# Eight of sixteen rotation products of w_down moved from the token blocks to the gap before the feed-forward part

**Profiler page.** How to read it: one execution, slowest core, us unless ns; L and a number is a source line. 1 busy time by engine, 2 the same in 40 slices (tenths; PEclk the granted TensorE clock), 3 DMA queues, 4 the chain that set the end, 5 groups by cost and what they waited for, 6 DMA issues and landing times. The chain is left out here.

```text
span 394.2 us, 5883 instructions; the slowest of 8 cores (387.8 to 394.2 us)
## 1 busy us (share of the span) xinstructions
PE 334.0 (85%) x2060; PEld 271.6 (69%) x2060; DVE 272.3 (69%) x461; ACT 198.1 (50%) x368; POOL 149.7 (38%) x203
## 2 busy tenths in 40 slices
PE   1568799999999999999858699757593799999994
PEld 1457577777777677777746597444572689999993
DVE  2479986899699956994996732999765446444324
ACT  2355555458534665348732737443052276566531
POOL 3357253103321203103843724755104058555640
PEclk9969999999999999999996879878588699999999
DMA  7993340070020304208300133000085126553201
GB/s 196 320 315 123 107 85 1 0 229 38 1 108 9 99 0 153 63 0 88 127 0 0 23 106 123 6 2 2 2 252 201 53 81 222 179 164 127 59 0 53
DMA packets 19716, 36.65 MB, mean 93 GB/s; under 512 B 4456, under 2 KB 6248, under 8 KB 18664
## 3 DMA queue, kind: packets, MB, share of 16 engines
q1 hardware_dynamic: 17288, 34.42, 27.4%
q0 software_dynamic: 2400, 1.87, 3.5%
HBM read 32.67 MB, written 4.92 MB: 95 GB/s over the span
## 5 line engine op out<-in xcount | busy, mean ns | idle before, releaser
L1068 PE MATMUL pj<-xt_hi,w_hi 128*128 128x256 f32 (+4 forms) x240 | 92.5, 386 | 14.3 <-ACT dt_heads L665 6.7
L1070 PE MATMUL pj<-xt_hi,w_lo 128*128 128x256 f32 (+4 forms) x240 | 83.3, 347 | 0.0
L1069 PE MATMUL pj<-xt_lo,w_hi 128*128 128x256 f32 (+4 forms) x240 | 83.2, 347 | 0.0
L1068 PEld LDWEIGHTS pj<-xt_hi,w_hi 128*128 128x128 f32 (+1 forms) x240 | 47.1, 196 | 24.4 <-issue 14.9
L627 ACT ACTIVATE raw<-pj 128x512 f32<-128x512 f32 (+1 forms) x46 | 23.4, 509 | 61.0 <-PE pj L1070 60.8
L1069 PEld LDWEIGHTS pj<-xt_lo,w_hi 128*128 128x128 f32 (+1 forms) x240 | 47.3, 197 | 8.7 <-issue 4.2
L1070 PEld LDWEIGHTS pj<-xt_hi,w_lo 128*128 128x128 f32 (+1 forms) x240 | 47.1, 196 | 5.8
L839 DVE SCALAR_TENSOR_TENSOR even_blocks<-raw,scan_vectors,even_blocks 128x256 f32<-128x256 f32 (+1 forms) x84 | 47.4, 625 | 0.2
L472 POOL COPY halo<-raw 128x3 f32<-128x3 f32 x46 | 12.5, 273 | 75.1 <-ACT odd_blocks L628 46.3
L839 DVE SCALAR_TENSOR_TENSOR odd_blocks<-raw,scan_vectors,odd_blocks 128x512 f32<-128x512 f32 x54 | 38.4, 771 | 0.6 <-ACT odd_blocks L628 0.5
L1640 PE MATMUL gu_ps<-xt_hi,gu_w_hi 128*128 128x256 f32 x128 | 36.3, 283 | 0.9 <-DVE xt_lo L1564 0.9
(11 more groups left out here) (232 smaller groups left out, 746.0 us busy)
## 6 DMA issues: line engine op xcount, KB each, us to landing
gu_w_raw<-in_w_gate SPq DMA_DIRECT2D x16, 256.0 KB, 3.1
gu_w_raw<-in_w_up SPq DMA_DIRECT2D x16, 256.0 KB, 4.0
dn_w_raw<-rotated_dram SPq DMA_DIRECT2D x16, 256.0 KB, 2.7
u_tiles<-in_u SPq DMA_DIRECT2D x3, 1024.0 KB, 10.7
odd_blocks<-in_w_in SPq DMA_DIRECT2D x10, 256.0 KB, 9.9
z<-in_w_down SPq DMA_DIRECT2D x2, 1024.0 KB, 10.1
rotated_dram<-z SPq DMA_DIRECT2D x2, 1024.0 KB, 6.3
odd_blocks<-in_w_out SPq DMA_DIRECT2D x2, 1024.0 KB, 8.3
```

Source lines behind the costliest of these rows:

```text
L1068: nc.tensor.matmul(dst, w_hi[:, n, k, 0:m], hi[:, k], start=(k == 0), stop=False)
L1069: nc.tensor.matmul(dst, w_hi[:, n, k, 0:m], lo[:, k], start=False, stop=False)
L1070: ins = nc.tensor.matmul(dst, w_lo[:, n, k, 0:m], hi[:, k], start=False, stop=(k == KD - 1))
```

**Starting point.**

| | before |
|---|---|
| median of 3 runs | 401.11 us (397.61 to 411.41) |
| profiled execution, its own time | 395.99 us |
| its span (slowest core, core 4) | 394.2 us |
| spans of the cores | 387.8 to 394.2 us |
| mean granted TensorE clock of core 4 | 0.931 |
| PE busy | 334.0 us (85%) |
| DVE, ACT, POOL busy | 272.3, 198.1, 149.7 us |

**Reference program.**

```
x = u + mamba(layernorm(u))       # in-projection, causal conv, chunked scan, gate, RMS norm, out-projection
x = x + ffn(layernorm(x))
# ffn:
x  = fwht(x * SU_ug) / SCALE
h  = silu(x @ W_gate.T * s_g) * (x @ W_up.T * s_u)      # INTER = 2048
x  = fwht(h * SU_dp) / SCALE                            # Walsh-Hadamard over 2048
out = x @ W_down.T * (Wscale_dp * SCALE)                # HIDDEN = 512
```

**Change tried.** Eight slices stay in the blocks, in two chunks of four at eight of the former places. The other eight are loaded into the free blocks of `odd_blocks` at the start of the out phase, multiplied on TensorE behind the out-projection into the two `gu_ps` banks, copied back by ScalarE, stored to `rotated_dram`, and read back as before once the stores have landed. VectorE's residual add waits on the same semaphore as the new loads.

```diff
-ROT_CHUNKS = 4
-ROT_ROWS = NI // ROT_CHUNKS
+ROT_CHUNKS = 2
+ROT_ROWS = 4
+EARLY = ROT_CHUNKS * ROT_ROWS
+LATE = NI - EARLY
-ROT_SLOTS = {(1, i): n for n, i in enumerate((1, 3, 5, 7, 9))}
-ROT_SLOTS |= {(2, i): 5 + n for n, i in enumerate((1, 3, 5, 7, 9))}
-ROT_SLOTS |= {(3, i): 10 + n for n, i in enumerate((1, 3, 5, 7, 9))}
-ROT_SLOTS |= {(4, 1): 15}
+ROT_SLOTS = {slot: n for n, slot in enumerate([(1, i) for i in (1, 3, 5, 7, 9)] + [(2, i) for i in (1, 5, 9)])}
...
@@ scan phase, SyncE
-            load_rot(2)
             load_u(3)
             store_rot(0)
             load_u(4)
-            sp.wait_ge(rot_out, 16)
-            load_rot(3)
             store_rot(1)
             sp.wait_ge(xnt_ps, KD * NBK)
             load_z(0)
-            sp.wait_ge(rot_out, 16 * 2)
-            store_rot(2)
-            sp.wait_ge(rot_out, 16 * 3)
             load_z(1)
-            store_rot(3)
...
@@ out phase, SyncE
-            for e in range(GU_RAW):
+            wd, ro = (w.rearrange("(p b) c -> p b c", b=NI) for w in (w_down, rotd))
+            for e in range(2):
                 load_gu(sp, e)
+            for n in range(LATE):
+                sp.dma_start(spare[:, n, :], wd[:, EARLY + n, :]).then_inc(residual_and_late_in, 16)
+            for e in range(2, GU_RAW):
+                load_gu(sp, e)
+            sp.wait_ge(residual_and_late_in, 16 * (1 + LATE))
+            for n in range(LATE):
+                sp.wait_ge(late_done, n + 1)
+                sp.dma_start(ro[:, EARLY + n, :], spare[:, n, :]).then_inc(stored, 16)
+            sp.wait_ge(stored, 16 * LATE)
             for n in range(DN_RAW):
                 load_dn(sp, n)
...
@@ out phase, ScalarE
             high_weights(0)
             high_weights(1)
+            for n in range(LATE):
+                act.wait_ge(late_ps, n + 1)
+                nc.scalar.activation(spare[:, n, :], gu_ps[n % 2][:], ACT.Copy).then_inc(late_done, 1)
...
@@ out phase, VectorE
-            dve.wait_ge(x1_in, 16)
+            dve.wait_ge(residual_and_late_in, 16 * (1 + LATE))
...
@@ out phase, TensorE, behind the out-projection
+            pe.wait_ge(residual_and_late_in, 16 * (1 + LATE))
+            for n in range(LATE):
+                if n >= 2:
+                    pe.wait_ge(late_done, n - 1)
+                nc.tensor.matmul(gu_ps[n % 2][:], tile_had[:], spare[:, n, :], start=True, stop=True).then_inc(late_ps, 1)
             pe.wait_ge(xn_done, OT)
...
             def gate_up(e):
+                if e == 0:
+                    pe.wait_ge(late_done, LATE)
```

More of the change, by code:

```diff
@@ L83 @@
 GU_RAW, DN_RAW = 6, 3
-ROT_CHUNKS = 4
-ROT_ROWS = NI // ROT_CHUNKS
+ROT_CHUNKS = 2
+ROT_ROWS = 4
+EARLY = ROT_CHUNKS * ROT_ROWS
+LATE = NI - EARLY
 LOW = P // NI
-ROT_SLOTS = {(1, i): n for n, i in enumerate((1, 3, 5, 7, 9))}
-ROT_SLOTS |= {(2, i): 5 + n for n, i in enumerate((1, 3, 5, 7, 9))}
-ROT_SLOTS |= {(3, i): 10 + n for n, i in enumerate((1, 3, 5, 7, 9))}
-ROT_SLOTS |= {(4, 1): 15}
-assert len(ROT_SLOTS) == NI
+ROT_SLOTS = {slot: n for n, slot in enumerate([(1, i) for i in (1, 3, 5, 7, 9)] + [(2, i) for i in (1, 5, 9)])}
+assert len(ROT_SLOTS) == EARLY
 def r32(ap):
@@ L133, in build @@
         had32 = sb("had32", [P, P])
+        tile_had = sb("tile_hadamard", [P, P])
         fv_in = outer.enter_context(nc.semaphore("ffn_vectors_in"))
-        scan_phase(nc, a, ident, x1, y, z, spare, w_hi, w_lo, xt_hi, xt_lo, fv, had32, fv_in, csd, csg, rotd)
+        scan_phase(nc, a, ident, x1, y, z, spare, w_hi, w_lo, xt_hi, xt_lo, fv, had32, tile_had, fv_in, csd, csg, rotd)
         gu_raw = sb("gu_w_raw", [P, GU_RAW, 2, KD, P])
@@ L147, in load_dn @@
             sp.dma_start(dn_raw[:, n % DN_RAW], rotd[n * P:(n + 1) * P, :]).then_inc(dn_in[n % DN_RAW], 16)
-        out_phase(nc, a, ident, x1, y, z, spare, w_hi, w_lo, xt_hi, xt_lo, fv, had32, gu_raw, dn_raw, gu_in, dn_in,
-                  load_gu, load_dn, out)
+        out_phase(nc, a, ident, x1, y, z, spare, w_hi, w_lo, xt_hi, xt_lo, fv, had32, tile_had, gu_raw, dn_raw, gu_in,
+                  dn_in, load_gu, load_dn, a["w_down"], rotd, out)
 def own_slot(n):
@@ L161, in out_slot, with scan_phase @@
     return own_slot(TI + t if t < free else t - free)
-def scan_phase(nc, a, ident, x1, y, z, spare, w_hi, w_lo, xt_hi, xt_lo, fv, had32, fv_in, csd, csg, rotd):
+def scan_phase(nc, a, ident, x1, y, z, spare, w_hi, w_lo, xt_hi, xt_lo, fv, had32, tile_had, fv_in, csd, csg, rotd):
     with ExitStack() as ctx:
@@ L234, in scan_phase @@
         rot_mem = sb("rotated", [P, TI, OWN])
-        rot = [m[:].rearrange("p t c -> p (t c)").rearrange("p (b c) -> p b c", c=DM) for m in (z, rot_mem, y, z)]
+        rot = [m[:].rearrange("p t c -> p (t c)").rearrange("p (b c) -> p b c", c=DM) for m in (z, rot_mem)]
         assert ROT_ROWS * DM == TI * OWN
@@ L238, in scan_phase @@
         signed_low = sb("signed_low", [P, LOW])
-        tile_had = sb("tile_hadamard", [P, P])
         dr = rot_mem[:].rearrange("p t c -> p (t c)").bitcast(BF16).rearrange("p (k r c) -> p k r c", k=2, r=GRP)
@@ L293, in scan_phase @@
         skip_ready, skip_added = sem("skip_ready"), sem("skip_added")
-        rot_in, rot_out = [sem(f"rot_in{i}") for i in range(3)], sem("rot_out")
+        rot_in, rot_out = [sem(f"rot_in{i}") for i in range(ROT_CHUNKS)], sem("rot_out")
         tile_had_ready, rot_ps, rot_done = sem("tile_had_ready"), sem("rot_ps"), sem("rot_done")
@@ L366, in load_rot @@
             def load_rot(c):
-                sp.dma_start(rot[c], wd[:, c * ROT_ROWS:(c + 1) * ROT_ROWS]).then_inc(rot_in[c % 3], 16)
+                sp.dma_start(rot[c], wd[:, c * ROT_ROWS:(c + 1) * ROT_ROWS]).then_inc(rot_in[c], 16)
             def store_rot(c):
@@ L1059, in rotate @@
                     c = n // ROT_ROWS
-                    pe.wait_ge(rot_in[c % 3], 16 * (c // 3 + 1))
+                    pe.wait_ge(rot_in[c], 16)
                 if n:
@@ L1221, in _ @@
             pe.wait_ge(setup, SETUP)
-            pe.wait_ge(rot_done, NI)
+            pe.wait_ge(rot_done, EARLY)
             pe.wait_ge(ee_ready, 1)
@@ L1303, in _, with out_phase @@
                     differences(j + 1)
-def out_phase(nc, a, ident, x1, y, z, spare, w_hi, w_lo, xt_hi, xt_lo, fv, had32, gu_raw, dn_raw, gu_in, dn_in,
-              load_gu, load_dn, out):
+def out_phase(nc, a, ident, x1, y, z, spare, w_hi, w_lo, xt_hi, xt_lo, fv, had32, tile_had, gu_raw, dn_raw, gu_in,
+              dn_in, load_gu, load_dn, w_down, rotd, out):
     with ExitStack() as ctx:
@@ L1353, in out_phase @@
         o_ps, n_ps = dn_ps, hr_ps[1]
-        ones_set, x1_in, squared = sem("ones_set"), sem("x1_in"), sem("squared")
+        ones_set, residual_and_late_in, squared = sem("ones_set"), sem("residual_and_late_in"), sem("squared")
         hi_done, lo_done, sq_summed = sem("hi_done"), sem("lo_done"), sem("sq_summed")
@@ L1366, in out_phase @@
         root_step = sem("root_step")
+        late_ps, late_done = sem("late_ps"), sem("late_done")
         block = ctx.enter_context(nc.Block())
@@ L1375, in _ @@
         def _(sp):
-            sp.dma_start(x1[:], a["u"][TOK0[NBK]:].rearrange("(t p) d -> p t d", p=P)).then_inc(x1_in, 16)
-            for e in range(GU_RAW):
+            sp.dma_start(x1[:], a["u"][TOK0[NBK]:].rearrange("(t p) d -> p t d", p=P)).then_inc(residual_and_late_in, 16)
+            wd, ro = (w.rearrange("(p b) c -> p b c", b=NI) for w in (w_down, rotd))
+            for e in range(2):
                 load_gu(sp, e)
+            for n in range(LATE):
[7 more added lines that the diff above has]
+            sp.wait_ge(stored, 16 * LATE)
             for n in range(DN_RAW):
@@ L1393, in _ @@
                 sp.dma_start(outv[:, i, :], ffn[:, i, :]).then_inc(stored, 16)
-            sp.wait_ge(stored, 16 * OT)
+            sp.wait_ge(stored, 16 * (LATE + OT))
         @block.gpsimd
```

**Estimate beforehand.** TensorE was taken to set the pace in the token blocks. The terms summed as 401.1 - 6 + 1.3 + 1 - 1 = 396.4 us, stated as 395.5 because the base includes a high run; 8 in 10 between 390 and 401.

**Outcome.** The kernel now needs 1.5% less time.

| | before | changed |
|---|---|---|
| first comparison, median | 400.78 us (4 runs, 397.61 to 411.41) | 393.57 us (4 runs, 392.08 to 395.51) |
| ratio, 95% interval | | 0.9854, 0.9816 to 0.9891 |
| second comparison, median | 396.42 us (11 runs, 395.07 to 415.7) | 392.93 us (6 runs, 391.58 to 394.72) |
| ratio, 95% interval | | 0.9922, 0.9896 to 0.9948 |
| span of the profiled execution | 394.2 us | 393.7 us, and 391.1 us in the second comparison |

The ratios leave disturbed runs out, such as those of 411.41 and 415.7 us. The change is faster both times, by 1.5% and by 0.8%. Both profiled executions of the changed kernel are needed, because the first has a stretch of lower clock that the second lacks.

A forecast was written before the change was run, and what follows sets the result against it.

The forecast's parts named there:

- The reason given for a smaller gain in the blocks: Token blocks: VectorE, nearly full in one stretch, might make TensorE wait, cutting the estimated 7 us to 6 us.
- the terms behind the blocks: After the out-projection: 1.3 us for products outlasting the idle gap, 1 us for late loads, 1 us back from the clock.
- TensorE's time in full blocks: Token blocks: TensorE sets the pace without idle time, so eight products taken out free at most 8.2 us.
- The size: Token blocks: eight products removed free an estimated 7 us, counted as 6 us gained.
- The hole behind the out-projection: Between out-projection and transposes: eight products of about 1 us fill 6.93 us of idle TensorE, exceeding it by at most 1.3.
- The wait for the loads: Residual add: 3.5 MB at 250 GB/s takes 14 us, landing about when the out-projection ends; 1 us added.
- The clock kept up: Hadamard products: TensorE no longer idles before them, so a granted clock above the earlier mean 0.67 gives back 1 us.
- The way to the slower side: Behind the out-projection: loads 3 us late, products at half clock, blocks give only 4 us: 409 us; over 2% slower 0.06.

**Why the prediction was right or wrong.**

The forecast was 395.5 us within 390 to 401, most likely inside 2%, from 6 us gained in the token blocks and 1.3 paid back behind them. Measured were 393.57 us against 400.78, and in a second comparison 392.93 against 396.42. The direction, the main mechanism and the range held. The reason given for a smaller gain in the blocks did not hold, the terms behind the blocks were mis-sized, and two kinds of lower clock were not foreseen. That 395.5 lies so near is partly luck: it starts from 401.1 us, while the same kernel later ran at about 396, and an estimate that was too dear for the gap behind the out-projection made up for part of what was too cheap elsewhere.

- **Main cause: TensorE's time in full blocks. Shown.** The forecast was that eight products out of a queue without idle time free about their own time. With the products out of the blocks and nothing put into the gap the kernel took 391.57 us against 395.99, 4.4 us less. With all of them left in their places and only these eight cut to 4 columns, loads, copies and stores as before, it took 392.37, 3.6 us less.
- **The size: 6 us was too much; the out phase of the slowest core starts 4.9 us earlier.** This step failed in its reason. The forecast put the products at 7 us and took 1 us off because VectorE, nearly full, might make TensorE wait. Six of the products gave 5.2 us inside the token blocks, read between the first and the last sum of decays there, 0.87 each, which is their full time. Taking out the last one, in the own block, did open a wait of 0.81 us for VectorE, on all eight cores; but on four cores the two products left gave 1.8 us, their full time, 7.0 us in all. On the other four, the slowest among them, the granted clock fell to 0.50 at that wait, and the two gave 0.3 to 0.4 us. So a lower clock, and not VectorE's pace, took about 1.4 us of the gain there. Without a product at that place the fall stands on 20 of 40 profiled cores, with one, even cut to 4 columns, on none of 24. Why it came on these cores and not on the others is open, and so is what leaving that one product in its place would give.
- **The hole behind the out-projection holds the products. Shown.** The forecast let them stand over by 1.3 us at most. Eight products whose results nothing uses, put there in the old kernel, changed nothing (395.82 us against 395.99, 1.0004); in the changed kernel the step from the residual add to the transposes grew by 0.3 us.
- **The wait for the loads: forecast 1 us, 2.1 us on the core that ends last.** This step failed in size. VectorE's residual add waits for 3.5 MB; the forecast took 250 GB/s and had them land with the end of the out-projection. In the second profiled execution of the changed kernel they were in time on four cores and 0.9 to 2.0 us late on the other four, the slowest among them; in the 16.4 us from the start of the out phase the slowest core's queues moved 267 GB/s, those of a core in time 326. With the loads kept and the products cut to 4 columns the kernel took 394.14 us, 2.1 us more than with nothing put into the gap, by the two ratios to the kernel before (0.9948 and 0.9895). Putting these loads first in the queue took the residual add's wait away, and the kernel still took 393.20 us against 392.93: on the slowest core ScalarE then waited 2.7 us for gate/up weights, ahead of the copies that free TensorE's banks. So the cost goes with the traffic; changing its order moved the wait to another engine.
- **The clock kept up: forecast 1 us back, measured 0.6.** The Hadamard stage from the transposes to the first gate/up product went from 10.4 to 9.8 us on the slowest core, at a granted clock of 0.83 instead of 0.67; on two other cores, at 1.00, it took 8.6 us.
- **The way to the slower side did not come.** The products were to run at half clock after a late load; the load was late by 2 us, and the granted clock in them was 1.00.
- **Sum.** -4.9 + 2.1 + 0.3 - 0.6 = -3.1 us, the difference of the two profiled spans (394.2 and 391.1 us, slowest cores); the forecast's terms make -4.7. The medians of the second comparison differ by 3.5 us.

In the first profiled execution the clock fell to 0.81 in the gate/up and down products on all eight cores, and these took 68.7 to 70.8 us instead of 67.1. I took that for the price of the filled hole. Neither the filled hole alone, nor the loads alone, nor the changed kernel a second time showed it, so these runs do not bear it out as an effect of the change. The mean granted clock was lower in all four runs of the first comparison (0.923 to 0.928) than in the six of the second (0.935 to 0.939), so it probably went with that comparison. What stays open is why the first comparison gave 1.5% and the second 0.8%: in the first the kernel before ran at 397.61 to 401.11 us in three of its four runs, later at about 396, and no trace of those slower runs is at hand.

**What to carry to other kernels.**

Work moved out of a stage where its engine has no idle time gains its own duration. Look at each place that it leaves: where it stood in front of a wait, the wait opens, and here the clock fell behind it on half of the cores, those that end last among them. A hole on one engine is free for that engine's work alone: what the work brings along, here 2 MB of loads in a stretch where the queues were already at 250 GB/s, is priced by which instruction waits for it and on the core that ends last. And before a shift of a clock is put down to a change, look at a second execution, and at the mean clock of the runs that were not traced.

**What the runs showed of the hardware.**

In one execution out of eight profiled, TensorE's granted clock sat at 0.81 for whole stretches of the full gate/up and down stage on all eight cores, between its two levels of 1.2 and 2.4 GHz (1.00 is 2.4 GHz). The stretches go by pairs of cores: 14.8 and 8.0 us on cores 0 and 1, 23.3 and 10.6 on 2 and 3, one of 15.2 on 4 and 5 and one of 15.2 on 6 and 7, at the same time of the span to 0.3 us within a pair. Cores 2, 3, 6 and 7 have such a stretch in the token blocks as well, from about 139 us. On core 4 two 2 us windows at the start of its stretch read

```profile
322.00:324.00 2.00, 2.00 (x18) 0.93 0.02 8
324.00:326.00 2.00, 2.00 (x12) 0.81 0.89 302
```

The engine was full from the first gate/up product on, 9 us before the fall, and through and behind the stretch.
The lower of the two levels, 0.50, followed a wait of 0.81 us in the token blocks, up to which TensorE was full (6.70 of 6.70 us on core 4): on 20 of the 38 profiled cores that had this wait, where it cost 1.4 us, and not on the other 18.

The queues reached 369 to 376 GB/s on a core for 7 us. The Trainium skill, "HBM Reference", section "Specifications (TRN2)", gives about 358 GB/s as the effective share of a core, when both cores that share a memory domain stream; the two windows lie slightly above it. The cores' traces have no common clock, so no run here shows whether the neighbouring core was loading at that moment.
